# Column sums in four stripes transposed by VectorE, single-tile loads, and later item-feature products in a graph-recommendation kernel

**Trace summary.** The page is one execution under the profiler, slowest core; times in us unless marked ns, Lnnn a source line. Parts: engine busy times, 40 slices in busy tenths (PEclk is TensorE's granted clock), DMA queues, the critical chain, the costliest instruction groups (busy, mean ns, idle before and its releaser), DMA issues.

```text
span 56.9 us, 1060 instructions
## 1 busy us (share of the span) xinstructions
PE 49.4 (87%) x397; PEld 26.1 (46%) x397; DVE 25.5 (45%) x43; ACT 26.6 (47%) x56; POOL 15.0 (26%) x34
## 2 busy tenths in 40 slices
PE   3999579999589999999999999999999999997000
PEld 1347165333133232444679746555656574962000
DVE  0001305019998989631549080097008807519200
ACT  4406427519999994600004380296028717439100
POOL 2000053350767878259990000000000000000000
PEclk9999999999999999999999999999999999999995
DMA  0798999999999999999999999945991499597991
GB/s 0 181 379 251 351 381 422 417 443 409 403 401 407 394 411 429 423 428 419 432 419 428 435 402 428 420 173 249 409 409 38 197 396 409 219 405 291 375 371 46
DMA packets 5476, 19.78 MB, mean 348 GB/s; under 512 B 608, under 2 KB 1504, under 8 KB 5472
## 3 DMA queue, kind: packets, MB, share of 16 engines
q1 hardware_dynamic: 5328, 19.53, 86.9%
q10 hardware_dynamic: 144, 0.19, 0.9%
HBM read 13.57 MB, written 6.14 MB: 346 GB/s over the span
## 4 chain that ended last, share of the span: by engine, by line
PE 62%; DMA 14%; SPq 6%; DVE 3%; ACT 3%; POOL 2%; issue 1%; POOLq 0%
PE PB L436 19%; PE PB L453 17%; PE PB L361 15%; DMA R<-ratings 14%; PE PB L369 5%; DVE Y L330 3%; ACT Y L175 3%; SPq L129 3%; PE PB L420 3%; PE PB L408 1%; POOL du L229 1%; SPq L138 1%; SPq L135 1%; SPq L134 1%; POOL duEW L235 1%
## 5 line engine op out<-in xcount | busy, mean ns | idle before, releaser
L175 ACT ACTIVATE Y<-R 128x750 f32<-128x750 f32 x16 | 13.1, 821 | 8.0 <-DMA R<-ratings 7.7
L330 DVE TENSOR_SCALAR Y<-PB,du 128x375 f32<-128x375 f32 x16 | 9.7, 609 | 11.9 <-PE PB L453 11.6
L361 PE MATMUL PB<-R,duEW 128*64 128x375 f32 x64 | 12.0, 489 | 0.4 <-POOL duEW L235 0.4
L436 PE MATMUL PB<-RT,Z 125*64 125x128 f32 (+1 forms) x144 | 11.5, 311 | 0.0
L188 ACT ACTIVATE Y<-PB,du 128x375 f32<-128x375 f32 x16 | 9.2, 574 | 3.1 <-PE PB L453 2.5
L436 PEld LDWEIGHTS PB<-RT,Z 125*64 125x64 f32 x144 | 8.5, 137 | 2.7 <-issue 1.0
L287 DVE TENSOR_REDUCE Y<-R 128x750 f32<-128x1500 f32 x5 | 8.4, 1711 | 0.4 <-DMA R<-ratings 0.4
L182 ACT COPY U<-PB 128x128 f32<-128x128 f32 (+1 forms) x6 | 1.8, 302 | 14.3 <-PE PB L436 14.3
L453 PE MATMUL PB<-Vo,U 64*128 64x375 f32 x32 | 6.8, 501 | 0.0
L361 PEld LDWEIGHTS PB<-R,duEW 128*64 128x64 f32 x64 | 3.8, 135 | 5.8 <-issue 3.6
L453 PE MATMUL PB<-Vs,U 64*128 64x375 f32 x32 | 6.5, 482 | 0.0
(11 more groups left out here) (41 smaller groups left out, 26.1 us busy)
## 6 DMA issues: line engine op xcount, KB each, us to landing
RT<-ratings_T SPq DMA_DIRECT2D x8, 768.0 KB, 17.1
scores<-Y SPq DMA_DIRECT2D x6, 750.0 KB, 4.1
R<-ratings SPq DMA_DIRECT2D x10, 375.0 KB, 10.6
R<-ratings SPq DMA_DIRECT2D x3, 750.0 KB, 9.0
scores<-Y SPq DMA_DIRECT2D x5, 187.5 KB, 3.4
FT<-item_feat_T SPq DMA_DIRECT2D x1, 375.0 KB, 6.7
scores<-Y SPq DMA_DIRECT2D x1, 375.0 KB, 2.5
WET<-weights_emb_T SPq DMA_DIRECT2D x1, 320.0 KB, 3.1
```

Of the source, the lines that this page charges most:

```text
L175: nc.scalar.activation(Y[:, t % 8 * ITEMS:(t % 8 + 1) * ITEMS], R[:, t, :], ACT.Identity, accum_out=rsum[:, t:t + 1]).then_inc(s_rsum, 1)
L330: nc.vector.tensor_scalar(scores_out(j, x, 1), PB[SLOTS[n % 3][1]][:, 0:HALF], du[:, 2 * j + 1:2 * j + 2], None, ALU.mult).then_inc(s_Y[1], 1)
L361: last = nc.tensor.matmul(PB[B_G][H * b:H * b + H, 0:HALF], duEW[:, t, :], R[:, t, b * HALF:(b + 1) * HALF], start=(t == 0), stop=(t == TI ...
L436: last = nc.tensor.matmul(bank[H * s:H * s + H, at:at + k * P], Z[:, c, :], RT[0:IC, first:first + k, c, s, :], start=False, stop=(c == CH ...
```

**Timings so far.**

| what | before |
|---|---|
| median of 2 runs | 58.61 us (58.26 to 58.96) |
| profiled execution: time / span of the trace | 59.08 us / 56.9 us |
| TensorE matmul (PE) | 49.4 us, 87% of the span |
| VectorE (DVE) / ScalarE (ACT) / GpSimd (POOL) | 25.5 / 26.6 / 15.0 us |
| mean granted TensorE clock | 0.989 of full speed |
| chain that ended last | PE 62%, DMA 14%, SPq 6%, DVE 3%, ACT 3%, POOL 2% |
| transfers | 19.78 MB, mean 348 GB/s |

**Reference program.**

```python
d_u = jnp.clip(1.0 + R.sum(axis=1), 1e-08) ** (-0.5)
d_i = jnp.clip(1.0 + R.sum(axis=0), 1e-08) ** (-0.5)
item_feats = item_feature_matrix @ feat_w + feat_b      # 750x128 @ 128x64
fu = d_u[:, None] * user_emb
fi = d_i[:, None] * item_feats
support_u = d_u[:, None] * (fu + R @ fi)
support_i = d_i[:, None] * (fi + R.T @ fu)
user_out = support_u @ gcn_w + gcn_b
item_out = support_i @ gcn_w + gcn_b
return user_out @ item_out.T                            # 2048x750
```

**Patch.** Tiles of R are loaded one by one, the item features `FT` after tile 7 instead of before tile 4. The column sums go to four groups of 32 partitions, each over 6 x 32 columns that overlap by one item; one VectorE 32x32 block transpose replaces the clamp, the two TensorE transposes and the copy, so item i of a chunk lies on partition 32s + i - 31s of stripe s, and `ratings_T`, `XT` and `Z` are laid out likewise over 128 partitions. `item_places` (`spread`) replaces the identity in `item_scales`. The feature products stand behind `aggregate(3)` and their transposes behind `aggregate(4)`; ScalarE writes a second, unpermuted copy `XN`. VectorE makes the last pair's `duEW` and half of its `Q` after `Z`; two `users_own` move into `propagate`.

```diff
-    LOADS = [(0, 1), (1, 1), (2, 1), (3, 1), (4, 2), (6, 2), (8, 2)] + [(t, 1) for t in range(10, TILES)]
+    STRIPES, STEP = P // ONE, IC // 4
+    LOADS = [(t, 1) for t in range(TILES)]
...
             load(3)
+            for n in range(4, 8):
+                load(n)
             sp.dma_start(FT[:, :], item_feat_T).then_inc(s_feat, 16)
-            for n in range(4, len(LOADS)):
+            for n in range(8, len(LOADS)):
                 load(n)
+            sp.dma_start(spread[:, :], item_places).then_inc(s_spread, 16)
...
+            act.wait_ge(s_X, 1)
+            act.wait_ge(s_fw, 1)
+            nc.scalar.activation(XN[:, :], PB[B_X][:, 0:HALF], ACT.Identity, bias=FW[:, H:H + 1]).then_inc(s_XN, 1)
...
-            nc.gpsimd.tensor_tensor(di[:, :], cdeg[:, :], half_neg[0:IC, 0:CH], ALU.pow).then_inc(s_di, 1)
-            scaled(PAIRS - 1)
+            nc.gpsimd.tensor_tensor(di[:, :], cdeg[:, :], half_neg[:, 0:CH], ALU.pow).then_inc(s_di, 1)
...
-            dve.wait_ge(s_X_mm, 1)
-            dve.wait_ge(s_fw, 1)
-            nc.vector.tensor_scalar(XT[:, :], PB[B_X][:, 0:HALF], FW[:, H:H + 1], None, ALU.add).then_inc(s_X, 1)
+            def features_moved():
+                dve.wait_ge(s_X_mm, 1)
+                dve.wait_ge(s_fw, 1)
+                items = PB[B_X][:, 0:HALF]
+                nc.vector.tensor_scalar(XT[:, :].rearrange("p (c a r) -> p c a r", a=STRIPES, r=ONE),
+                                        bass.AP(items.tensor, items.offset,
+                                                [list(items.ap[0]), [IC, CH // 2], [STEP, STRIPES], [1, ONE]]),
+                                        FW[:, H:H + 1], None, ALU.add).then_inc(s_X, 1)
 
             for j in range(EARLY // 2, LATE // 2):
+                if j == 5:
+                    features_moved()
...
-            for t in range(8):
-                nc.vector.scalar_tensor_tensor(out=Q[:, t, :], ...
+            own(range(0, 4))
             dve.wait_ge(s_cs_mm, 1)
-            nc.vector.tensor_scalar(csum[:, :], PB[B_CS][0:3 * ONE, 0:WIDE], 1.0, FLOOR,
-                                    ALU.add, ALU.max).then_inc(s_csum, 1)
-            dve.wait_ge(s_ct, 1)
-            nc.vector.tensor_copy(cdeg[:, :].rearrange("p (a k) -> p a k", k=2),
-                                  PB[B_CT][0:IC, 0:2 * P].rearrange("p (k a r) -> p a k r", k=2, r=ONE)[:, 0:3, :, 0]
-                                  ).then_inc(s_cdeg, 1)
+            nc.vector.transpose(csum[:, :, :].rearrange("p k q -> p (k q)"),
+                                PB[B_CS][:, 0:CH * ONE]).then_inc(s_csum, 1)
+            dve.wait_ge(s_csum, 1)
+            nc.vector.tensor_scalar(cdeg[:, :], csum[:, :, 0], 1.0, FLOOR, ALU.add, ALU.max).then_inc(s_cdeg, 1)
+            last = slice(TILES - 2, TILES)
+            dve.wait_ge(s_du, PAIRS)
+            nc.vector.tensor_tensor(duEW[:, last, :], EW[:, PAIRS - 1, :, :], du[:, last].unsqueeze(2)
+                                    .to_broadcast([P, 2, H]), ALU.mult).then_inc(s_duEW_last, 1)
...
+            own(range(4, 8))
             dve.wait_ge(s_DI, 1)
-            dve.wait_ge(s_X, 1)
-            nc.vector.tensor_tensor(V1[:, :], PB[B_DI][:, 0:HALF], XT[:, :], ALU.mult).then_inc(s_V1, 1)
+            dve.wait_ge(s_XN, 1)
+            nc.vector.tensor_tensor(V1[:, :], PB[B_DI][:, 0:HALF], XN[:, :], ALU.mult).then_inc(s_V1, 1)
...
             def column_sums(source, first=False, final=False):
-                for a in range(3):
-                    last = nc.tensor.matmul(PB[B_CS][ONE * a:ONE * a + ONE, 0:WIDE], ones[:, :],
-                                            source[:, WIDE * a:WIDE * a + WIDE], start=first, stop=final)
+                chunks = source.rearrange("p (k i) -> p k i", k=CH)
+                for a in range(STRIPES):
+                    last = nc.tensor.matmul(PB[B_CS][ONE * a:ONE * a + ONE, 0:CH * ONE], ones[:, :],
+                                            chunks[:, :, STEP * a:STEP * a + ONE], start=first, stop=final)
...
-                                                di[:, k:k + 1].to_broadcast([IC, H]), ident[0:IC, 0:IC],
+                                                di[:, k:k + 1].to_broadcast([P, H]), spread[:, :],
...
                 for j in pairs:
-                    if j >= 4:
+                    if j >= 2:
                         users_own(j)
...
-                                                RT[0:IC, first:first + k, c, s, :],
+                                                RT[:, first:first + k, c, s, :],
...
             column_sums_of_tile(3)
-            features()
             aggregate(1)
-            features_by_item()
-            for j in range(2, 5):
+            for j in range(2, 6):
                 column_sums_of_part(j - 2)
                 aggregate(j)
-            column_sums_of_part(3)
-            aggregate(5, (0,))
+                if j == 3:
+                    features()
+                if j == 4:
+                    features_by_item()
             column_sums_of_tile(TILES - 2)
             column_sums_of_part(4)
             column_sums_of_tile(TILES - 1)
-            aggregate(5, (1,))
-            column_sums_by_item()
             aggregate(6)
-            for j in range(4):
+            for j in range(2):
                 users_own(j)
+            aggregate(PAIRS - 1)
             item_scales()
-            aggregate(PAIRS - 1)
             pe.wait_ge(s_Z, 1)
             propagate(0)
```

More of the change, by code:

```diff
@@ L13, in lightgcn_scores @@
     small: bass.AP,
+    item_places: bass.AP,
     scores: bass.AP,
@@ L33, in lightgcn_scores @@
     ONE = 32
-    WIDE = ITEMS // 3
+    STRIPES, STEP = P // ONE, IC // 4
     EARLY, LATE = 4, TILES - 2
-    LOADS = [(0, 1), (1, 1), (2, 1), (3, 1), (4, 2), (6, 2), (8, 2)] + [(t, 1) for t in range(10, TILES)]
+    LOADS = [(t, 1) for t in range(TILES)]
     GROUPS = [(0,), (1,), (2, 3), (4, 5), (6,), (7,)]
@@ L75, in lightgcn_scores @@
         EW = sb("EW", [P, PAIRS, 2, H])
-        XT = sb("XT", [P, HALF])
+        XT = sb("XT", [P, CH // 2 * P])
+        XN = sb("XN", [P, HALF])
         half_neg = sb("half_neg", [P, TILES])
@@ L84, in lightgcn_scores @@
         Q = sb("Q", [P, TILES, H])
[L85 to L88, removed]
+        spread = sb("spread", [P, IC])
+        csum = sb("csum", [P, CH, ONE])
+        cdeg = sb("cdeg", [P, CH])
+        di = sb("di", [P, CH])
+        Z = sb("Z", [P, CH, H])
         V1 = sb("V1", [P, HALF])
@@ L96, in lightgcn_scores @@
         PB = [ctx.enter_context(nc.psum_tensor(f"PB{i}", [P, 512], f32)) for i in range(8)]
-        B_U, B_G, B_X, B_CS, B_DI, B_CT, B_XT = (0, 1), 2, 3, 4, 5, 6, 7
+        B_U, B_G, B_X, B_CS, B_DI, B_XT = (0, 1), 2, 3, 4, 5, 7
         SLOTS = [(4, 5), (6, 7), (2, 3)]
@@ L107, in lightgcn_scores @@
         s_sdeg, s_bS, s_Q, s_QP = (sem(f"s_{n}") for n in ("sdeg", "bS", "Q", "QP"))
-        s_part, s_cs_mm, s_csum, s_ct, s_cdeg = (sem(f"s_{n}") for n in ("part", "cs_mm", "csum", "ct", "cdeg"))
+        s_part, s_cs_mm, s_csum, s_cdeg = (sem(f"s_{n}") for n in ("part", "cs_mm", "csum", "cdeg"))
+        s_spread, s_duEW_last, s_XN = sem("s_spread"), sem("s_duEW_last"), sem("s_XN")
         s_di, s_DI, s_Z = sem("s_di"), sem("s_DI"), sem("s_Z")
@@ L265, in _ @@
             pool.wait_ge(s_sdeg, 2)
-            pool.wait_ge(s_duEW, PAIRS)
+            pool.wait_ge(s_duEW, PAIRS - 1)
+            pool.wait_ge(s_duEW_last, 1)
             biased(slice(8, 16))
@@ L292, in _, with own @@
             dve.wait_ge(s_duEW, 4)
-            for t in range(8):
-                nc.vector.scalar_tensor_tensor(out=Q[:, t, :], in0=gb_row, scalar=sdeg[:, t:t + 1],
-                                               in1=duEW[:, t, :], op0=ALU.mult, op1=ALU.add).then_inc(s_Q, 1)
-            dve.wait_ge(s_cs_mm, 1)
-            nc.vector.tensor_scalar(csum[:, :], PB[B_CS][0:3 * ONE, 0:WIDE], 1.0, FLOOR,
-                                    ALU.add, ALU.max).then_inc(s_csum, 1)
-            dve.wait_ge(s_ct, 1)
-            nc.vector.tensor_copy(cdeg[:, :].rearrange("p (a k) -> p a k", k=2),
-                                  PB[B_CT][0:IC, 0:2 * P].rearrange("p (k a r) -> p a k r", k=2, r=ONE)[:, 0:3, :, 0]
-                                  ).then_inc(s_cdeg, 1)
+            def own(tiles):
+                for t in tiles:
+                    nc.vector.scalar_tensor_tensor(out=Q[:, t, :], in0=gb_row, scalar=sdeg[:, t:t + 1],
+                                                   in1=duEW[:, t, :], op0=ALU.mult, op1=ALU.add).then_inc(s_Q, 1)
+            own(range(0, 4))
+            dve.wait_ge(s_cs_mm, 1)
+            nc.vector.transpose(csum[:, :, :].rearrange("p k q -> p (k q)"),
[6 more added lines that the diff above has]
+                                    .to_broadcast([P, 2, H]), ALU.mult).then_inc(s_duEW_last, 1)
             dve.wait_ge(s_di, 1)
@@ L307, in _ @@
             nc.vector.tensor_tensor(Z[:, :, :].rearrange("p (b c) h -> p c b h", b=2),
```

(30 more changed lines are left out.)

**Predicted.** TensorE was taken to bound the kernel from 15.90 us; propagation start 29.26 - 1.6 + 1.4 - 0.39 - 0.37 + 0.2, about 28.5. With 0.37 given back, about 0.4 us is left: 58.2 us, between 57.3 and 59.0.

**Effect.** Slower: a run takes 1.4% more time than it did.

The changed kernel took 59.75 us (median of 11 runs, 59.15 to 60.34) against 59.1 us for the kernel before (10 runs, among them the two of the table above, 58.26 to 60.79): ratio 1.0139, 95% interval 1.0072 to 1.0205. It is slower, by 0.65 us between the medians and by 1.4% in the ratio. All ratios here compare only runs in the faster of the chip's two states, so they differ a little from the quotients of the medians. The profiled execution took 59.75 us, its span is 57.8 us (before: 59.08 and 56.9), at a mean granted clock of 0.998.

A forecast was written before the change was run, and what follows sets the result against it.

The forecast's parts named there:

- The unbroken work on TensorE: TensorE from the aggregation of tiles 4 and 5 through propagation to the scores: starts about 1.6 us sooner, near 14.3.
- 1.4 us more for the feature products: Feature products (0.85 us) and their transposes (0.59 us) move from gaps before 15.90 us into TensorE's unbroken stretch.
- 0.39 and 0.37 us less for the column-sum and user transposes: TensorE before the propagation: column-sum transposes go (0.39 us); two of four user transposes move behind its start (0.37 us).
- the four-stripe sums: TensorE before the propagation: four column-sum products for three cost an estimated 0.2 us more.
- The last tile lands when it did: Loads: the last tile arrives at the same time as before, since the bytes ahead of it are the same.
- Of the 0.76 us gained there: Start of propagation 0.76 us earlier; 0.37 given back to user transposes in the propagation, about 0.4 us left at the end.
- The shorter road to the item scales: Path to the item scales: gains nothing by itself, because TensorE has aggregations to do meanwhile.
- Slower, at 59.7 us: VectorE's late pair sums and item scales make TensorE stand about 1.5 us before the propagation: 59.7 us, chance 0.10.

**Why the prediction was wrong.**

The main cause of the measured outcome: four small VectorE operations (Q, the users' own terms, for tiles 4 to 7), moved by the change behind Z, ran beside two GpSimd operations (bS and GpSimd's half of Q, for tiles 8 to 15) and stood still while those ran. They took 2.52 us in place of 0.86. This put V1, the first of the steps to the scaled item rows, at 29.89 us, and TensorE idled 1.2 us before the first score. With GpSimd's two operations held back until after Vs, the last of those steps, and nothing else changed, the ratio to the kernel before went from 1.0139 to 0.9888. With the four operations put back ahead of the column sums it went to 0.9848. With only those four operations (and their transposes) moved in the kernel before, it was 1.0195.

Point by point:

- *The unbroken work on TensorE starts 1.6 us earlier, near 14.3 us, because the features' load no longer stands before tile 4 and tiles come singly.* Right: the aggregation of tiles 4 and 5 started at 14.12 us, 1.78 us earlier. The work behind it was not unbroken, though.
- *It holds 1.4 us more for the feature products, 0.39 and 0.37 us less for the column-sum and user transposes, and 0.2 us more for the four-stripe sums.* Right in sum, and that partly by luck: the propagation was to begin 0.76 us earlier and began 0.69 us earlier (28.40 against 29.09 in the timeline). The feature products took 0.80 and their transposes 0.55 us, as forecast. But the four-stripe sums were cheaper, not dearer (three groups in a row took 1.13 us, 23.54 to 24.67, after 1.40 before, 22.57 to 23.97), and taking two of the four user transposes out saved 0.22 us (0.59 to 0.37), not 0.37. TensorE's busy time in the stretch grew by 0.18 us (13.19 to 13.37) and not by 0.84. Against that it idled 0.91 us there, which the forecast put at nothing: 0.50 us of it for a pair sum and 0.33 for scaled embeddings.
- *The last tile lands when it did.* Not in this trace: the last row sum began at 23.40 us instead of 22.95. It did not hold TensorE up, which had no wait from 22.12 us to the propagation.
- *Of the 0.76 us gained there, 0.37 is given back and about 0.4 us is left at the end.* This is the step that failed. It takes the start of the propagation for what sets the end, and puts the wait for the item rows at nothing. The first score needs two things, the propagated users and the scaled item rows (V1, V2, V3, Vo). Before, these were about equally late: Vo ended at 31.47 us and the first score began at 31.81, when the propagation let go of TensorE. The forecast moved one of the two 0.76 us earlier and did not reckon the other, on which the diff had put four more operations. After the change Vo ended at 32.24 and the first score began at 32.38 us, 0.57 later than before; with the 0.37 us for the two user transposes that now come after it, that is 0.94 us. The last three VectorE operations start 0.94 us later too (52.01 against 51.07), and the span grew by 0.9.
- *The shorter road to the item scales gains nothing by itself.* Right: `di`, the scales themselves, was ready at 26.94 us, and TensorE came to the item scales at 27.77.
- *Slower, at 59.7 us, only if VectorE delivers the pair sums and the item scales so late that TensorE stands 1.5 us before the propagation.* The time is near the measured 59.75 us by coincidence. VectorE was named, but for other operations: the pair sums cost TensorE the one wait of 0.50 us, and the long stop came behind the propagation.

Even with the four operations counted at their undisturbed 0.27 us each, the forecast would have stood: 0.86 us from 27.45 ends at 28.3, before the item scales were done at about 28.6. It was the overlap that had to be seen. The trace of the kernel before held a sign of it:

```profile
21.63 0.71 POOL L229 TENSOR_TENSOR du<-rdeg,half_neg 128x2 f32<-128x2 f32 x1
21.80 1.79 DVE L294 SCALAR_TENSOR_TENSOR Q<-S,sdeg,duEW 128x64 f32<-128x64 f32 x8
...
22.41 0.51 POOL L235 TENSOR_TENSOR duEW<-EW,du 128x128 f32<-128x128 f32 x1
...
L294 DVE SCALAR_TENSOR_TENSOR Q<-S,sdeg,duEW x8: 270/276/422, 21.8 to 23.3; 128x64 f32<-128x64 f32 x8
```

One of the eight Q operations lasted 422 ns against a median of 276, while a GpSimd operation that usually takes 0.40 us (a `duEW`) ran beside it for 0.51.

The Trainium skill's page "SBUF — State Buffer", section "Who interferes with whom", says that a VectorE instruction with two SBUF inputs contends with a GpSimd instruction that reads SBUF, and that the one that issues second stands until the first is done. The long stalls agree: the third Q operation, with both tensors in SBUF, lasted 1.29 us, until GpSimd's 1.33 us operation was over; in the kernel before, V1 and V2, with one input in PSUM, took 0.55 us each beside GpSimd's bS and Q, as they did with GpSimd out of the way. One overlap does not agree: in the rows above three Q operations began (21.80, 21.99 and 22.19) while GpSimd's `du` ran, a power over 128x2 with both inputs in SBUF, and took 0.28 us each.

What stays open: why `du` let VectorE pass. Then the size of what is left of the change: without the overlap it gained 0.8 to 1.2 us on the kernel before (58.3 and 57.93 against 59.09), where 0.4 was forecast. How much of that is the earlier start of the propagation cannot be read from one profiled execution of each kernel: with GpSimd held back it began at 27.78 us, with the operations put back at 28.47, though neither edit touches the loads, and their last row sums began at 22.79 and 23.43.

**What to carry to other kernels.**

When a change shortens one of two paths into a point where both must arrive, reckon the other one too: here it had 0.3 us of slack, and the diff put work on it. Before moving a VectorE operation, look at what GpSimd does at its new time: small operations with two inputs in SBUF cost 0.27 us alone and up to 1.3 us beside a GpSimd operation over 128x512 elements. Long GpSimd work whose result is needed late (here at 39.74 us, 10 us after it was done) can be held back by a wait until the critical chain is through; here that brought 1.45 us.

**What the runs showed of the hardware that was not expected.**

Where it came, the stall lasted to the end of the GpSimd operation: of the four Q operations two lasted 0.92 and 1.29 us, and the two that ran in between and after took 0.27 us. It came beside GpSimd's multiplications and additions over 128x128 and 128x512 elements, and not beside its power over 128x2. GpSimd hardly noticed: 1.04 us for bS and 1.33 for Q beside VectorE, 1.04 and 1.27 us when held back. In the chain of waits such a stall has no releaser. It shows up as "issue" in the middle of an engine's run, or as a maximum far above the median in the answer for a line.
